# A vision-transformer block on eight cores: the plain pairs' second MLP product taken by token in f32r passes

### What does this kernel compute?

```python
h = tokens(x)                                  # 197 tokens of 192 features per image
h = h + attn(_layernorm(h))                    # block "a": relu(1 + s + s*s/2), 12 heads
# block "b": first half of the batch "large", second half "small" (three nested widths)
nl, ns = _ln(h[:B2]), _ln(h[B2:])
a_large = _attn_branch(nl, ..., H, C)
a_small = sum(g[i] * _attn_branch(ns, ..., H // ALPHA[i], C // ALPHA[i]) for i in range(3))   # ALPHA = 1, 2, 3
y = h + concat(a_large, a_small)
def _mlp_branch(xp, w1, b1, w2, b2, keep_ch):
    cmask = arange(C) < keep_ch
    hid = gelu(xp * cmask @ w1 + b1)           # 192 -> 768
    return (hid @ w2 + b2) * cmask             # 768 -> 192
m_large = _mlp_branch(_ln(y[:B2]), ..., C)
m_small = sum(g[i] * _mlp_branch(_ln(y[B2:]), ..., C // ALPHA[i]) for i in range(3))
out = y + concat(m_large, m_small)             # and h is added once more
```

### Which lines change?

- In plain pairs, VectorE splits each Gelu output (new step `part`) into a high f32r part and the rest; `fc2` then multiplies token tiles of 99 by f32r weights in three passes, 12 matmuls of 192 columns per block of the hidden layer. The result lies by token, so `res` falls away there; GpSimd adds the bias row and VectorE adds the residual at the end, and the rows go to an output of their own.
- In small pairs, `res` becomes six PSUM transposes, where it was eight products by the identity.
- The 32-row block (rows 96 to 128 of the weights' order) of the first MLP product of small pairs is one product over 96 stacked rows (`w_mid`, `x_mid`), where it was three products over 32 rows; VectorE makes the stacks.
- `mrow` transposes the 16 row maxima in one transposition of 99x16, where it made four of 99x4; ScalarE copies 16x99 instead of 4x396.
- Two weight preparations (w_mid, the split of w_fc2) are added, the hidden buffer's slots are shared with the split outputs, and `MERGE` is new throughout.

```diff
     start = [(p, "b", "res", 0)]
     if branches(p) == 1:
-        return (inner(p, 0, (0, 1)) + start + inner(p, 0, (2,)) + outer(0) + inner(p, 0, (3,)) + outer(1) + inner(p, 0, (4,))
-                + outer(2) + inner(p, 0, (5,)) + outer(3) + outer(4) + outer(5))
+        steps = inner(p, 0, (0,)) + parts(0) + inner(p, 0, (1,)) + parts(1)
+        for m in range(2, HC):
+            steps += inner(p, 0, (m,)) + outer(m - 2) + parts(m)
+        return steps + outer(HC - 2) + outer(HC - 1)
...
 def hid_slot(p, n, m):
 
-    return n * 3 + m % 3 if branches(p) == 3 else m
+    return (n if branches(p) == 3 else 2) * 3 + m % 3
...
+            elif what == "part":
+                taken, last = [2 * (m % 3), 2 * (m % 3) + 1], (p, "b", "fc2", m)
...
+    if (what, n) == ("xT", 4) and (p, x) == (1, "b"):
+        found += [(0, "b", "fc1", 6 + m) for m in range(HC)]
...
 MERGE = """
...
 """
...
             if task == "fc1":
                 wait_loads(v, "fc1")
-                store(w_fc1, raw["fc1"])
+                link(nc.vector.tensor_copy(w_fc1[:, 0:3:2, :], raw["fc1"]))
+                nc.vector.tensor_copy(w_mid[0:32, :], w_fc1[96:128, 0, :].bitcast(f32))
+                nc.vector.tensor_copy(w_mid[32:64, :], w_fc1[96:128, 0, :].bitcast(f32))
+                link(nc.vector.tensor_tensor(w_fc1[:, 1:4:2, :], raw["fc1"], w_fc1[:, 0:3:2, :].bitcast(f32), ALU.subtract))
+                nc.vector.tensor_copy(w_mid[64:96, :], w_fc1[96:128, 1, :].bitcast(f32)).then_inc(sem["setup_done"], 1)
+            if task == "fc2":
+                wait_loads(v, "fc2")
+                link(nc.vector.tensor_copy(w_fc2_l[:, 0, :, :], w_fc2[:, :, :]))
+                nc.vector.tensor_tensor(w_fc2_l[:, 1, :, :], w_fc2[:, :, :], w_fc2_l[:, 0, :, :].bitcast(f32), ALU.subtract)\
+                    .then_inc(sem["setup_done"], 1)
...
+            if n == 1:
+                return nc.tensor.matmul(dst, w_mid[:, col:col + 128], x_mid[:, :], start=False, stop=False, skip_group_check=True)
...
+        def rows_mm(step):
...
+            for tt in range(4):
+                for j, (a, k) in enumerate(((0, 0), (1, 0), (0, 1))):
+                    ins = nc.tensor.matmul(psum[0:T, t + tt // 2, tt % 2 * D:tt % 2 * D + D], hid_l[:, m % 3, a, tt * T:(tt + 1) * T],
+                                           w_fc2_l[:, k, m, :], start=m == 0 and j == 0 and tt % 2 == 0, stop=m == HC - 1,
+                                           skip_group_check=True)
+            return ins
...
             if what == "mrow":
 
                 wait_read(pe, [(p, "b", "max", 4 * n + k) for k in range(4)])
-                for tt in range(4):
-                    ins = nc.tensor.transpose(psum[0:4, t, tt * T:(tt + 1) * T], neg_max[:, n, tt, :], ident[0:T, 0:T])
+                ins = nc.tensor.transpose(psum[0:16, t, 0:T], neg_max[:, n, :], ident[0:T, 0:T])
             if what == "res":
...
                     nc.tensor.matmul(psum[:, t, tt * T:(tt + 1) * T], yp[0:T, tt, 0:128], ident[0:T, 0:T],
-                                     start=tt == 0, stop=False, skip_group_check=True)
+                                     start=tt == 0, stop=False, is_transpose=True, skip_group_check=True)
                 for u in range(2):
-                    for i in range(2):
-                        ins = nc.tensor.matmul(psum[64 * i:64 * i + 64, t + 1, u * T:(u + 1) * T], yp[0:T, 2 * i + u, 128:D],
-                                               ident[0:T, 0:T], start=u == 0, stop=False, skip_group_check=True)
+                    ins = nc.tensor.matmul(psum[:, t + 1, u * T:(u + 1) * T], tail[:, p, u, :], ident[0:T, 0:T],
+                                           start=u == 0, stop=False, is_transpose=True, skip_group_check=True)
...
+            if what == "fc2" and branches(p) == 1:
+                pe.wait_ge(sem["part_ready"], plan.upto("part_ready", (p, "b", "part", n)))
+                if n == 0:
+                    wait_prepared(pe, "fc2")
+                rows_mm(step).then_inc(sem["fc2_done"], 1)
...
+                    nc.gpsimd.tensor_tensor(hp[:, :, :], hp[:, :, :], row_fc2[:, :].unsqueeze(1).to_broadcast([T, 4, D]),
+                                            ALU.add).then_inc(row_added, 1)
...
+                        for at in (0, 64):
+                            nc.vector.tensor_copy(x_mid[at:at + 32, :], xT[s][96:128, 0, :].bitcast(f32))
+                        nc.vector.tensor_tensor(x_mid[32:64, :], z[96:128, 0, :], xT[s][96:128, 0, :].bitcast(f32), ALU.subtract)\
+                            .then_inc(sem["middle_ready"], 1)
...
+            if what == "part":
+
+                wait_read(v, [(p, x, "fc1", n)])
+                wait_hid(v, step)
+                whole, (high, low) = hid[:, hid_slot(p, 0, n), :], [hid_l[:, n % 3, a, :] for a in range(2)]
+                nc.vector.tensor_copy(high, whole).then_inc(part_link, 1)
+                parted[0] += 1
+                v.wait_ge(part_link, parted[0])
+                nc.vector.tensor_tensor(low, whole, high.bitcast(f32), ALU.subtract).then_inc(sem["part_ready"], 1)
+            if what == "out" and branches(p) == 1:
...
+                for i in range(2):
+                    at = yp[0:T, 2 * i:2 * i + 2, :]
+                    nc.vector.tensor_tensor(at, psum[0:T, t + i, 0:2 * D].rearrange("p (u n) -> p u n", u=2), at, ALU.add)\
+                        .then_inc(sem["rows_made"], 1)
```

More of the change, by code:

```diff
@@ L95, in stages @@
         "b_out": project_out(p, "b"),
-        "mlp_norm": [(p, "b", "stats", 2), (p, "b", "stats", 3), (p, "b", "norm", 1), (p, "b", "sum", 0)] + transposes(p, "b", 2),
+        "mlp_norm": [(p, "b", "stats", 2), (p, "b", "stats", 3), (p, "b", "norm", 1), (p, "b", "sum", 0), (p, "b", "xT", 5), (p, "b", "xT", 4)],
         "mlp": mlp(p) + [(p, "b", "out", 0)],
@@ L120, in hid_holders @@
     for p in range(PAIRS):
[L121 to L125, removed]
+        for step in mlp(p):
+            what, m = step[2], step[3] % 6
+            if what == "fc1":
+                taken = [hid_slot(p, step[3] // 6, m)]
+                last = (p, "b", "fc2" if branches(p) == 3 else "part", m)
+            elif what == "part":
+                taken, last = [2 * (m % 3), 2 * (m % 3) + 1], (p, "b", "fc2", m)
+            else:
+                continue
+            before = list(dict.fromkeys(held[k] for k in taken if k in held))
+            if before:
+                found[step] = before
+            for k in taken:
+                held[k] = last
     return found
@@ L177, in needs @@
     task = {("qk", 0): f"in_{x}", ("proj", 0): "out_a" if x == "a" else f"out_{SET_OF[p]}", ("residual", 0): "const_a",
-            ("const", 0): "mask", ("out", 0): "mask"}.get((what, n))
+            ("const", 0): "mask", ("out", 0): "mask", ("sum", 0): "mask"}.get((what, n))
     if task:
         found.append((0, "w", task, 0))
+    if what == "fc2" and branches(p) == 1:
+        found.append((0, "w", "fc2", 0))
     if what == "fc1":
@@ L189, in needs @@
             if what in ("norm", "back"):
-                found.append((q, z, "xT", 2 * m + 1))
+                found += transposes(q, z, m)
             if what == "xT":
@@ L214, in shares_bank_of @@
     if what in ("fc2", "out"):
-        return (p, x, "res", 0)
+        first = (p, x, "res" if branches(p) == 3 else "fc2", 0)
+        return None if step == first else first
     return None
@@ L223, in bank_width @@
         return 0
-    if what in SCORE_STEPS or what == "res":
+    if what in SCORE_STEPS or what == "res" or (what, n, branches(p)) == ("fc2", 0, 1):
         return 2
@@ L233, in keeps_bank @@
     p, x, what, n = step
-    return x in "ab" and (what == "res" or (what == "pv" and n % 2 == 0) or (what == "fc1" and branches(p) == 3 and n >= 12))
+    return x in "ab" and (what == "res" or (what, n, branches(p)) == ("fc2", 0, 1) or (what == "pv" and n % 2 == 0) or (what == "fc1" and branches(p) == 3 and n >= 12))
 def frees_bank(step):
@@ L258, in signals @@
     if x == "w":
-        return {"setup_done": 1} if what not in ("affine", "const_a", "fc2") else {}
+        return {"setup_done": 1} if what not in ("affine", "const_a") else {}
     if what == "tok":
@@ L262, in signals @@
     if what == "xT":
-        return {full: 1, back: 1, "xT_ready" if gained(step) else "hi_ready": 1}
+        s = {full: 1, back: 1, "xT_ready" if gained(step) else "hi_ready": 1}
+        if n == 4 and branches(p) == 3:
+            s["middle_ready"] = 1
+        return s
     if what in ("v", "back", "proj", "mrow"):
@@ L337, in inputs @@
         "proj": [("xT", 2), ("xT", 3)] + [("residual" if x == "a" else "const", 0)],
-        "fc1": [("xT", 4), ("xT", 5)], "mix": [("fc1", 6 * k + n) for k in range(3)], "res": [("sum", 0)],
-        "fc2": [("mix", n) if branches(p) == 3 else ("fc1", n), ("res", 0)],
-        "out": [("fc2", m) for m in range(HC)],
```

(61 more changed lines are left out.)

93 lines of the change are left out of this document (60 added, 33 removed).

### What does the profiler show before the change?

The page is one execution under the profiler, slowest core; times in us unless marked ns, Lnnn a source line. Parts: engine busy times, 40 slices in busy tenths (PEclk is TensorE's granted clock), DMA queues, the critical chain, the costliest instruction groups (busy, mean ns, idle before and its releaser), DMA issues.

```text
span 303.8 us, 7388 instructions; the slowest of 8 cores (296.0 to 303.8 us)
## 1 busy us (share of the span) xinstructions
PE 278.1 (92%) x2884; PEld 217.0 (71%) x2884; DVE 179.9 (59%) x439; ACT 191.2 (63%) x324; POOL 58.9 (19%) x50
## 2 busy tenths in 40 slices
PE   2889999999999989989499989897999999999995
PEld 2779996787787877778376678655758776875752
DVE  5146595765764967766867257961597675592000
ACT  1003438768798659988044988589886867847421
POOL 8012310101920002745000300036120001203000
PEclk9999999999999999999956999999898799999999
DMA  6384986270278273005500081000181000000111
GB/s 173 114 248 116 261 225 214 51 193 2 59 192 226 89 162 82 4 3 112 130 1 4 5 199 42 2 3 0 24 217 45 2 1 5 2 2 0 42 42 40
DMA packets 10649, 25.33 MB, mean 83 GB/s; under 512 B 2864, under 2 KB 4728, under 8 KB 10616
## 3 DMA queue, kind: packets, MB, share of 16 engines
q1 hardware_dynamic: 10616, 24.87, 30.7%
HBM read 8.95 MB, written 1.22 MB: 33 GB/s over the span
## 4 chain that ended last, share of the span: by engine, by line
PE 63%; DMA 11%; SPq 9%; DVE 7%; ACT 5%; issue 4%; ACTq 0%
PE psum L621 40%; SPq L739 8%; PE psum L753 6%; PE psum L646 5%; DMA k_st_b<-qk_hi_b 4%; DMA img<-in_x 4%; PE psum L847 3%; PE psum L757 3%; PE psum L788 2%; DVE neg_max L1105 2%; DMA bias_fc<-in_b_fc 2%; PE psum L643 2%; PE psum L852 2%; PE psum L859 1%; ACT probs L947 1%
## 5 line engine op out<-in xcount | busy, mean ns | idle before, releaser
L947 ACT ACTIVATE probs<-psum 99x792 f32<-99x792 f32 x96 | 73.5, 829 | 21.8 <-PE psum L621 21.5
L1105 DVE TENSOR_REDUCE neg_max<-psum 99x4 f32<-99x788 f32 x48 | 45.0, 974 | 11.1 <-PE psum L621 10.8
L621 PE MATMUL psum<-w_tok,img 128*99 128x192 f32 x192 | 36.8, 350 | 8.1 <-DMA img<-in_x 8.1
L995 POOL TENSOR_TENSOR rstd_b<-ve_b,neg_half 99x8 f32<-99x8 f32 (+1 forms) x8 | 10.8, 1349 | 156.4 <-DVE ve_b L1073 156.4
L621 PEld LDWEIGHTS psum<-w_tok,img 128*99 128x99 f32 x192 | 33.2, 180 | 9.8 <-DMA img<-in_x 9.0
L967 ACT ACTIVATE hid<-psum,bias_fc 128x396 f32<-128x396 f32 x48 | 26.9, 589 | 18.5 <-PE psum L621 11.9
L621 PE MATMUL psum<-k_st_b,q_st_b 63*99 63x198 f32 x192 | 18.5, 302 | 6.2 <-DMA k_st_b<-qk_hi_b 5.2
L912 ACT ACTIVATE xn<-h,shift_a,rstd_a 99x192 f32<-99x192 f32 x16 | 7.5, 537 | 24.8 <-DVE shift_a L1080 24.8
L621 PEld LDWEIGHTS psum<-k_st_b,q_st_b 63*99 63x99 f32 x192 | 13.0, 187 | 12.8 <-issue 10.4
L621 PE MATMUL psum<-probs,vt_a 99*32 99x198 f32 (+1 forms) x384 | 20.7, 336 | 0.2 <-ACT probs L947 0.2
L753 PE MATMUL psum<-hid,w_fc 128*32 128x396 f32 x192 | 20.8, 504 | 0.0
(11 more groups left out here) (123 smaller groups left out, 506.3 us busy)
## 6 DMA issues: line engine op xcount, KB each, us to landing
img<-in_x SPq DMA_DIRECT2D x16, 297.0 KB, 4.5
q_st_a<-qk_hi_a SPq DMA_DIRECT2D x16, 148.5 KB, 2.9
k_st_a<-qk_hi_a SPq DMA_DIRECT2D x16, 148.5 KB, 3.1
q_st_b<-qk_hi_b SPq DMA_DIRECT2D x16, 148.5 KB, 2.9
k_st_b<-qk_hi_b SPq DMA_DIRECT2D x16, 148.5 KB, 3.1
q_st_a<-qk_lo_a SPq DMA_DIRECT2D x8, 148.5 KB, 3.2
k_st_a<-qk_lo_a SPq DMA_DIRECT2D x8, 148.5 KB, 3.0
q_st_b<-qk_lo_b SPq DMA_DIRECT2D x8, 148.5 KB, 3.1
```

What stands on the lines that cost most here:

```text
L621: return nc.tensor.matmul(dst, lhs, rhs, start=first, stop=last)
L947: nc.scalar.activation(probs[0:T, 2 * (w % 2) + n % 2, :, :], psum[0:T, t:t + 2, 0:TP], func, bias=bias)\
L995: nc.gpsimd.tensor_tensor(rstd[k][:, first:2, :], ve[k][:, first:2, :], neg_half[:, 4 * first:8].rearrange("p (a b) -> p a b", b=4), ALU.p ...
L1105: nc.vector.tensor_reduce(dst, src, AX.X, ALU.max, negate=True).then_inc(sem[f"bank_read{t}"], 1)
```

### How long did it take before?

| what | value |
|---|---|
| time, median of 3 runs (lowest to highest) | 304.66 us (304.54 to 305.76) |
| profiled execution: span of the slowest core (core 2), which is this execution's time | 303.8 us |
| spans of the other cores | 296.0 to 300.2 us |
| mean granted TensorE clock, core 2 / others | 0.961 / 0.970 to 0.981 |
| TensorE busy (core 2) | 278.1 us, 92% |
| VectorE busy | 179.9 us, 59% |
| ScalarE busy | 191.2 us, 63% |
| GpSimd busy | 58.9 us, 19% |
| TensorE waits for image loads / for the key-query stacks of b, in all | 8.1 us / 5.2 us |
| TensorE busy in the stretch 200 to 240 us, granted clock | 36.73 of 40 us, 0.87 |
| TensorE busy in the stretch 240 to 275 us, granted clock | 34.84 of 35 us, 1.00 |
| TensorE busy in the stretch 275 to 290 us, granted clock | 15.00 of 15 us, 1.00 |
| VectorE, 128x396 multiply of `hid` by a scalar, one | 0.42 us |
| VectorE, 128x396 subtraction from PSUM into f32r, one | 0.57 us |

### Did it help?

Faster: a run takes 8.3% less time than it did.

| | before | after |
|---|---|---|
| time, median (lowest to highest), 4 runs each | 305.21 us (304.54 to 307.66) | 281.0 us (280.33 to 281.87) |
| ratio of the times, 95% interval | | 0.917 (0.911 to 0.923) |
| profiled execution: span of the slowest core | 303.8 us | 280.1 us |
| median span of the eight cores | 298.8 us | 277.3 us |

The profiled execution after took 281.87 us by its own time. The forecast was 295.8 us with a range of 289.5 to 301 us: the direction held, the size did not. The kernel lost 24 us where 8.9 were forecast.

A forecast was written before the change was run, and what follows sets the result against it. TensorE was taken as the bound, busy 278.1 of 303.8 us and full at the end. Its 11.4 us net saving, less 1 us for the last split and 1.5 us of waits, gave 8.9 us: 304.7 to 295.8 us, range 289.5 to 301.

The forecast's parts named there:

- The 32-row block: First MLP product, small pairs: 36 products of 7.9 us become twelve over 96 rows, 3.2 us; 4.7 us less.
- 1.5 us of the gain turn into waits: Allowance for waits for attention's chains and image loads, around 130 and 220 us: 1.5 us.
- the new order as the way to a slower kernel: Middle: order and shared hidden slots open gaps; some 14 us of gaps and low clock give 307 us; slower, chance 0.05.
- the idle time of the kernel before: Stretches around 130 and 220 us were said to have idle time and a lower clock already.
- low clock behind new gaps: Middle: TensorE's granted clock falls at new gaps, as at 0.87 between 200 and 240 us; part of the 307 us case.
- The sum of TensorE's work: All TensorE terms: 14.4 us removed and 3.0 us added, a net 11.4 us less.
- The maxima's transposes: In mrow, 36 of 48 transposes go, at 0.14 us each: 5.0 us less.
- The small pairs' residual: Small pairs' res, taken as equally dear as the plain pairs', becomes 12 transposes at 0.14 us: 1.5 us less.
- The second product with its residual: Plain pairs: res goes whole, 3.2 us less; the second MLP product gets dearer, 3.0 us more.
- the 3.0 us added: Second MLP product: 1.25 us a block instead of 1.00 us, 0.25 us more in each of 12 blocks.
- VectorE still has room: VectorE gains about 12 us of splits and some 6 us of preparation and stacks on 179.9 us, and has room.
- The last split: At the very end it stands between the Gelu and fc2; 1 us allowed.

### Why was the prediction wrong in size?

The main cause of the outcome is the new order, and that lighter operations pay only in it. Measured as a ratio to the kernel before: lighter operations in the old order 1.010, new order with the old operations 0.965 (10.7 us less), both 0.917. The forecast treated the order only as a risk and the operations as the whole gain.

1. The forecast took TensorE as what bounds the kernel, from its 92% busy share and the full stretch at the end, and took work removed from it as time removed from the end. This failed for the kernel as it was ordered. Three small savings were put in and the old order kept: one transpose for the maxima, one product over stacked rows, the small pairs' residual by transposes. TensorE's work at full clock fell by 7.9 us and the median time stayed at 305.1 us (ratio 0.999): waits took back 5.1 us and the lower clock 4.2 us. In the new order the same three savings brought about 10 us. On core 0, from 140 to 220 us, the old order keeps TensorE waiting 4.4 to 5.4 us of every 40 us, whatever operations it has. What took the savings back was waits for the row maxima (0.9 to 2.5 us) and for block a's output (0.1 to 1.7 us), both made by VectorE. A part of this is the 4.2 us of copies and stacks that the savings themselves give VectorE, and no run separates the two.

2. Next, the forecast let 1.5 us of the gain turn into waits, and saw the new order as the way to a slower kernel. This is the step that missed most: what the order gives was put at nothing. The order took waits away: 25.3 us to 19.6 us on the median core, and on the old operations alone 25.3 to 18.4 us and 6.5 to 3.4 us of clock, which is worth 10.7 us of time. The waits that went are for the stacks of keys and queries of block b (3.6 to 0.7 us, mean of the cores), for the low parts of its queries and keys (1.4 us to none) and for a copy of the transposed tokens (1.3 us to none). For the stacks, what the order provides is lead: 96, 102 and 107 matmuls, where there were 70, 87 and 63, between block b's last query-key projection and the first product that needs the stacks made from it, a chain of 8 to 11 us over ScalarE, VectorE and DMAs. Taking that lead back by moving one product in three pairs raised the time from 281 to a median of 298.9 us. But TensorE then waited 9.2 us a core for the stacks, where the kernel before, with nearly the same counts of matmuls, waited 3.6 us. So this shows that the new order needs its lead, not how much the old one lost for want of it. Adding lead to the old order by moving maxima later and a projection ahead made it slower (median 312.0 us), so lead is not all that the new order has; what else it has was not taken apart. The forecast also placed the idle time of the kernel before around 130 and 220 us; the slice with the most, in which TensorE is busy for about half, lies at 144 to 152 us, and the lowest clock (0.5) follows it.

3. The clock. Before, every core had stretches at a granted clock of 0.5, the 1.2 GHz level, behind waits in the middle (around 150 us, and mostly again between 170 and 238 us). They cost 6.5 us on the median core and 11.3 us on the slowest. After, the middle has one such stretch left, near 210 us, on six of the eight cores. All eight had three waits of 0.2 to 0.5 us between 203 and 209 us, and three had one of 1.2 to 1.9 us around 196 us; of the two cores that kept the full clock, one had such a longer wait too. A milder stretch (0.81) lies before 46 us and cost 2.4 us; its cause is not shown. The Trainium skill, "TensorE: Matmul & The Clock Gate", section "What's actually happening", says that the gate sets the clock by how busy TensorE has lately been. The traces agree in direction: the new order with the old operations had 18.4 us of waits and lost 3.4 us to the clock, the old order with the new operations 34.4 us and 11.3 us. But the sum of the waits alone does not set the loss: the kernel before had 25.3 us of waits and lost 6.5 us, and the same with later maxima 26.0 us and 13.2 us. The forecast named low clock behind new gaps as a way in which the new order could lose; it was the old order that lost more by it.

4. The sum of TensorE's work was forecast at 11.4 us less and measured 13.7 us less. The maxima's transposes were put at 5.0 us and gave 3.0 us of work (3.7 us by their rows), as a single one is busy for 0.25 us and not for the 0.14 us of one in a row; with four transposes put back for each one the kernel took a median of 284.5 us. The 32-row block was put at 4.7 us and gave 4.9 us of work, though each of its new products was busy for 4.4/12 = 0.37 us and not 0.26 us, and its rows fell by only 3.5 us; with the three products put back the kernel took 289 us. The small pairs' residual was put at 1.5 us. The new order with these three savings did 8.5 us less work than the new order alone, which leaves about 0.6 us for it; its rows are 1.0 + 0.7 = 1.7 us after, as forecast. The second product with its residual was put at 0.2 us less (3.0 us added, 3.2 us removed) and gave 5.0 us less: with it alone undone the kernel did 258.3 us of work instead of 253.3 and took about 284 us. The mis-sized term is the 3.0 us added. It compared two unlike measures: 1.00 us for the old product, the distance of two starts back to back, and 1.25 us for the new one, busy time per record. By the distance of starts the new one takes 1.07 us, and by busy time the old one 1.38 us and the new one 1.20 us. In turn with the first MLP product, which is how part of the blocks run, a turn took 2.25 us before and 2.00 us after: 0.07 us less for the second product and 0.18 us less for the unchanged first one beside it.

5. For that product, the Trainium skill, "FP8 and Floating Point Precision", section "TensorE Precision Notes", counts four passes for true FP32. An estimate by it: 4 x (396 + 198) = 2376 columns a block before, against 12 x 192 = 2304 after, so nearly even. The traces agree roughly for blocks back to back (1.00 us before, 1.07 us after).

6. That VectorE still has room held as far as its busy time goes, from 179.9 to 202.5 us. The last split, between the last Gelu and the last second product, was allowed 1 us; on the slowest core TensorE waits for nothing after 262 us, so it cost nothing there. TensorE waits 2.3 us for two earlier splits. Without splits, or with them in the old order, it has no such wait.

### What carries over to other kernels?

A high busy share does not say that saved work comes off the time: look at the stretches where the engine waits, and ask whether the next product there is ready when work ahead of it gets shorter. Where engines walk a fixed order, measure each long chain across engines (here 8 to 11 us from projection to stacks) and the time of the work that stands in front of its consumer; when operations get shorter, or another engine gets more to do, the order may have to be made anew with them. Compare two forms of an operation by one measure, both by the distance of starts or both by busy time. To judge a change that alters operations and order at once, cross the two: two extra kernels tell the parts from their joint effect.

### What did the runs show of the hardware that was not expected?

A wait of a few microseconds can cost more than itself. With one product moved forward in three pairs, waits grew by 9.4 us on the median core, its span by 13.2 us and the time by 18 us. One core lost 15.4 us to the granted clock of 0.5 after its waits, the median core 6.3 us; the longest of that core's four stretches at the low clock went from 170 to 188 us. So the slowest of eight cores lay at 295.9 us while the quickest had 286.6 us. And a transpose that stands alone between other products was busy for 0.25 us against 0.14 us for one of four in a row, so a quarter of the transposes took 45% of the time (3.0 of 6.7 us).
